# x1's transposes ahead of the value products, a third bank for the FFN's chunks, two GpSimd sums later

## The diff under test

- TensorE: both transposes of x1 come directly behind the keys and write the two `hidden` banks, where they wait for the last tanh of the previous FFN. Both value tiles follow.
- The third FFN chunk writes `work` bank 1, free once the keys are copied. From chunk 3 on the `hidden` banks take turns again; chunks 3 and 4 wait for the tanh three chunks back, where each waited for the one two back.
- Both transposes of probabilities come after chunk 6.
- VectorE: both sums with the output product come before the last norm's sums; the rest `x1T_lo` is made ahead of both value copies.
- GpSimd: `res2` is started before `x_gamma`; `x_gamma` (and so `res1` for the next step, which follows it) waits for the gate of FFN chunk 3. The last norm's small operations come before them.
- SyncE: the loads of swapped values are issued ahead of `x_in`, which waits for `x_gamma`.

```diff
--- before.py
+++ after.py
@@ -173,7 +173,8 @@
         work = ctx.enter_context(nc.psum_tensor("work", [P, 4, 512], F32))
         hidden = ctx.enter_context(nc.psum_tensor("hidden", [P, 2, 512], F32))
         y = ctx.enter_context(nc.psum_tensor("y", [P, 2, 512], F32))
-        wide = work[:, 0:2, :].rearrange("p b n -> p (b n)")[:, 0:KC * STEP]
+        wide = hidden[:, :, :].rearrange("p b n -> p (b n)")[:, 0:KC * STEP]
+        up = [hidden[:, 0, 0:STEP], hidden[:, 1, 0:STEP], work[:, 1, 0:STEP], *(hidden[:, (c - 1) % 2, 0:STEP] for c in range(3, FC))]
         scored = [b.rearrange("p b (h n) -> p b h n", n=NODES) for b in (y[:, :, 0:ROWS_OF * NODES],
                                                                           work[:, 2:4, 0:ROWS_OF * NODES])]
         mixed = [work[:, 2 * t:2 * t + 2, 0:KC * NODES].rearrange("p g (k n) -> p g k n", n=NODES) for t in range(TILES)]
@@ -297,13 +298,12 @@
                     for m in range(late):
                         load_late(m)
                 if a is not None:
+                    for t in range(TILES):
+                        swap_values(a, t)
                     sp.wait_ge(x_gamma_done.sem, x_gamma_done.upto(a - 1))
                     sp.wait_ge(consts, 3)
                     sp.dma_start(x_in[:, :, :], x.rearrange("(s t p) d -> s p t d", t=TILES, p=P)[a])\
                         .then_inc(x_loaded.sem, 16)
-                if a is not None:
-                    for t in range(TILES):
-                        swap_values(a, t)
                 if e is not None:
                     sp.wait_ge(z_normed.sem, z_normed.upto(e))
                     sp.wait_ge(consts, 3)
@@ -380,9 +380,8 @@
                     pe.wait_ge(k_copied.sem, k_copied.upto(a, 0))
                 token_major(work[:, 2 + t, 0:D], xT_hi, xT_lo, t, WV).then_inc(v_ready.sem, 1)
 
-            def transpose_x1(f, a):
-                if a is not None:
-                    pe.wait_ge(k_copied.sem, k_copied.upto(a))
+            def transpose_x1(f):
+                pe.wait_ge(h_tanh.sem, h_tanh.upto(f - 1))
                 for t in range(TILES):
                     pe.wait_ge(x1_done.sem, x1_done.upto(f, t))
                     for k in range(KC):
@@ -411,12 +410,10 @@
                                                kT[features, c, tokens], start=(n == 0), stop=(n == len(parts) - 1))
                 mm.then_inc(s_ready.sem, 1)
 
-            def transpose_probs(a, f, t):
+            def transpose_probs(a, t):
                 pe.wait_ge(s_scaled.sem, s_scaled.upto(a, t))
                 if t == 1:
                     pe.wait_ge(s_biased.sem, s_biased.upto(a, 1))
-                elif f is not None:
-                    pe.wait_ge(x1T_left.sem, x1T_left.upto(f))
                 else:
                     pe.wait_ge(k_copied.sem, k_copied.upto(a))
                 for j in range(PAIRS):
@@ -424,7 +421,9 @@
                                       prob[:, t, 2 * j:2 * j + 2, :].rearrange("p h n -> p (h n)"), idn[:, :])
                 mm.then_inc(pT_ready.sem, 1)
 
-            def contexts(a):
+            def contexts(a, f):
+                if f is not None:
+                    pe.wait_ge(h_tanh.sem, h_tanh.upto(f, 2))
                 for t in range(TILES):
                     pe.wait_ge(pT_copied.sem, pT_copied.upto(a, t))
                     pe.wait_ge(v_swapped[t].sem, v_swapped[t].upto(a))
@@ -448,13 +447,17 @@
                                                    start=(not last and c == 0), stop=(last == 1 and c == KC - 1))
                         mm.then_inc(c_ready.sem if last else c_half.sem, 1)
 
-            def hidden_chunk(f, c):
+            def hidden_chunk(f, c, a):
                 if c == 0:
                     pe.wait_ge(w_left, PIECES_FIRST + PIECES_LATE)
                     pe.wait_ge(x1T_rounded.sem, x1T_rounded.upto(f))
                     pe.wait_ge(x1T_left.sem, x1T_left.upto(f))
-                pe.wait_ge(h_tanh.sem, h_tanh.upto(f, c - 2))
-                product(hidden[:, c % 2, 0:STEP],
+                if c == 2:
+                    if a is not None:
+                        pe.wait_ge(k_copied.sem, k_copied.upto(a))
+                elif c > 2:
+                    pe.wait_ge(h_tanh.sem, h_tanh.upto(f, c - 3 if c < 5 else c - 2))
+                product(up[c],
                         (lambda k: w1_hi[:, k, c * P:(c + 1) * P], lambda k: w1_lo[:, k, c * P:(c + 1) * P]),
                         (lambda k: x1T_hi[:, k, :], lambda k: x1T_lo[:, k, :]), range(KC)).then_inc(h_ready.sem, 1)
 
@@ -477,25 +480,24 @@
                 if a is not None:
                     queries(a, f)
                     keys(a, f)
+                if f is not None:
+                    transpose_x1(f)
+                if a is not None:
                     values(a, 0)
-                if f is not None:
-                    transpose_x1(f, a)
-                if a is not None:
                     values(a, 1)
                     scores(a, 0)
                     scores(a, 1)
                 for c in range(FC):
                     if f is not None:
-                        hidden_chunk(f, c)
+                        hidden_chunk(f, c, a)
                         if c >= LAG:
                             down(f, c - LAG, a)
                     if a is not None:
-                        if c == 5:
-                            transpose_probs(a, f, 0)
                         if c == 6:
-                            transpose_probs(a, f, 1)
+                            transpose_probs(a, 0)
+                            transpose_probs(a, 1)
                         if c == 8:
-                            contexts(a)
+                            contexts(a, f)
                 if f is not None:
                     for c in range(FC - LAG, FC):
                         down(f, c, a)
@@ -571,9 +573,9 @@
             def tanh_chunk(f, c):
                 act.wait_ge(h_ready.sem, h_ready.upto(f, c))
                 act.wait_ge(h_gate.sem, h_gate.upto(f, c - 2))
-                act.activation(half[:, c % 2, :], hidden[:, c % 2, 0:STEP], ACT.Identity,
+                act.activation(half[:, c % 2, :], up[c], ACT.Identity,
                                bias=col[:, C_B1 + c:C_B1 + c + 1], scale=0.5)
-                act.activation(tanh[:, c % 2, :], hidden[:, c % 2, 0:STEP], ACT.Tanh,
+                act.activation(tanh[:, c % 2, :], up[c], ACT.Tanh,
                                bias=col[:, C_B1 + c:C_B1 + c + 1], scale=0.5).then_inc(h_tanh.sem, 1)
 
             def round_chunk(f, c):
@@ -782,11 +784,9 @@
             def body(i, a, f, e, n):
                 if f is not None:
                     add_output(f, 0)
+                    add_output(f, 1)
                 if e is not None:
                     last_sum(e, 0)
-                if f is not None:
-                    add_output(f, 1)
-                if e is not None:
                     last_sum(e, 1)
                 if a is not None:
                     query_pieces(a, 1)
@@ -795,11 +795,10 @@
                     finish_x1(f, 1)
                 if e is not None:
                     last_moments(e)
+                if f is not None:
+                    left_x1T(f)
                 if a is not None:
                     copy_values(a, 0)
-                if f is not None:
-                    left_x1T(f)
-                if a is not None:
                     copy_values(a, 1)
                     bias_scores(a, 0)
                     softmax_peak(a, 0)
@@ -887,12 +886,14 @@
             def body(i, a, f, e, n):
                 if f is not None:
                     rms(f, sq1, power1, scale1, rms1)
-                    add_gamma(f)
                     start_res2(f)
-                if a is not None:
-                    start_res1(a)
                 if e is not None:
                     last_norm(e)
+                if f is not None:
+                    pool.wait_ge(h_gate.sem, h_gate.upto(f, 3))
+                    add_gamma(f)
+                if a is not None:
+                    start_res1(a)
                 if f is not None:
                     rms(f, sq2, power2, scale2, rms2)
```

More of the change, by code:

```diff
@@ L797, in body @@
                     last_moments(e)
-                if a is not None:
-                    copy_values(a, 0)
                 if f is not None:
@@ L802, in body @@
                 if a is not None:
+                    copy_values(a, 0)
                     copy_values(a, 1)
@@ L889, in body @@
                     rms(f, sq1, power1, scale1, rms1)
+                    start_res2(f)
+                if e is not None:
+                    last_norm(e)
+                if f is not None:
+                    pool.wait_ge(h_gate.sem, h_gate.upto(f, 3))
                     add_gamma(f)
-                    start_res2(f)
                 if a is not None:
                     start_res1(a)
-                if e is not None:
-                    last_norm(e)
                 if f is not None:
```

## The computation

```python
q = split_heads(x @ wq + bq)
k = split_heads(x @ wk + bk)
v = split_heads(x @ wv + bv)
scores = jnp.einsum('bhqd,bhkd->bhqk', q, k) * scaling
scores = scores + attn_bias[:, None, :, :]
attn = jax.nn.softmax(scores, axis=-1)
ctx = jnp.einsum('bhij,bhjd->bhid', attn, v)
ctx = ctx.transpose(0, 2, 1, 3).reshape(b, n, d)
attn_out = ctx @ wo + bo
x = _rmsnorm(x + attn_out, alpha1, gamma1)
ff = jax.nn.silu(x @ w1 + b1) @ w2 + b2
x = _rmsnorm(x + ff, alpha2, gamma2)
return x
...
x = _layernorm(x + _L0_gnn_ref(...))
x = _layernorm(x + _L1_gnn_ref(...))
```

## Baseline

| what | before |
|---|---|
| time, median of 3 | 2344.55 us |
| the profiled execution, time / span | 2347.73 / 2345.9 us |
| TensorE busy, whole span | 2239.2 us, 95% |
| VectorE / ScalarE / GpSimd busy | 1597.1 / 1137.4 / 638.7 us |
| TensorE busy within 600 to 1200 us | 596.50 us of 600, clock 1.00 |
| VectorE busy within 600 to 1200 us | 403.31 us of 600 |
| GpSimd busy within 600 to 1200 us | 115.86 us of 600 |
| mean of a hidden product, x1T_lo with w_hi | 280 ns |
| mean of a hidden product, x1T_hi with w_hi (a chunk's first is of this kind) | 294 ns |

### Profiler output for the unedited kernel

How to read it: one execution, slowest core, us unless ns; L and a number is a source line. 1 busy time by engine, 2 the same in 40 slices (tenths; PEclk the granted TensorE clock), 3 DMA queues, 4 the chain that set the end, 5 groups by cost and what they waited for, 6 DMA issues and landing times. The chain is left out here.

```text
span 2345.9 us, 62386 instructions
## 1 busy us (share of the span) xinstructions
PE 2239.2 (95%) x21760; PEld 2113.3 (90%) x21760; DVE 1597.1 (68%) x3586; ACT 1137.4 (48%) x2748; POOL 638.7 (27%) x868
## 2 busy tenths in 40 slices
PE   4999999999999999999999995799999999999995
PEld 4999999999999999999999995688889888988884
DVE  5766766766766766767766764577777777777774
ACT  4555555555555555555555553334334333433342
POOL 0212212212212212212212111144444434444443
PEclk7999999999999999999999998799999999999997
DMA  5111111111111111111111102223222322322221
GB/s 182 36 36 35 41 36 35 41 36 35 41 37 36 39 41 37 35 42 35 35 42 35 35 29 76 72 69 96 76 75 82 92 76 75 89 82 76 75 85 56
DMA packets 118086, 133.88 MB, mean 57 GB/s; under 512 B 36128, under 2 KB 114336, under 8 KB 117792
## 3 DMA queue, kind: packets, MB, share of 16 engines
q1 hardware_dynamic: 118048, 133.39, 19.6%
HBM read 70.43 MB, written 25.17 MB: 41 GB/s over the span
## 5 line engine op out<-in xcount | busy, mean ns | idle before, releaser
L1130 PE MATMUL g_banks<-g_w_hi,g_hT_hi 128*128 128x384 f32 x1152 | 405.7, 352 | 13.0 <-issue 11.6
L1130 PE MATMUL g_banks<-g_w_lo,g_hT_hi 128*128 128x384 f32 x1152 | 391.3, 340 | 0.0
L1130 PE MATMUL g_banks<-g_w_hi,g_hT_lo 128*128 128x384 f32 x1152 | 390.9, 339 | 0.0
L748 DVE SCALAR_TENSOR_TENSOR gate<-tanh,half 128x256 f32<-128x256 f32 x384 | 162.9, 424 | 331.1 <-ACT tanh L576 329.2
L337 PE MATMUL hidden<-x1T_hi,w_hi 128*128 128x256 f32 x1152 | 338.8, 294 | 2.1 <-DVE x1T_lo L740 2.1
L574 ACT ACTIVATE half<-hidden,col 128x256 f32<-128x256 f32 x384 | 183.1, 477 | 306.5 <-PE hidden L337 303.1
L337 PE MATMUL hidden<-x1T_hi,w_lo 128*128 128x256 f32 x1152 | 324.1, 281 | 0.0
L337 PE MATMUL hidden<-x1T_lo,w_hi 128*128 128x256 f32 x1152 | 322.1, 280 | 0.0
L851 POOL TENSOR_SCALAR power<-power 128x2 f32<-128x2 f32 x64 | 14.2, 222 | 1055.9 <-ACT squares L562 1055.9
L470 PE MATMUL y<-w_hi,h_lo 128*128 128x384 f32 x768 | 259.3, 338 | 0.0
L470 PE MATMUL y<-w_hi,h_hi 128*128 128x384 f32 x768 | 258.9, 337 | 0.0
(11 more groups left out here) (142 smaller groups left out, 5255.5 us busy)
## 6 DMA issues: line engine op xcount, KB each, us to landing
g_acc<-g_itself SPq DMA_DIRECT2D x256, 96.0 KB, 2.1
xT_in<-in_xT SPq DMA_DIRECT2D x32, 384.0 KB, 3.1
x_in<-in_x SPq DMA_DIRECT2D x32, 384.0 KB, 3.0
scratch<-scratch SPq DMA_DIRECT2D x128, 96.0 KB, 2.1
mid<-normed SPq DMA_DIRECT2D x32, 384.0 KB, 2.7
g_m_in<-mid SPq DMA_DIRECT2D x32, 384.0 KB, 3.3
g_m_res<-mid SPq DMA_DIRECT2D x32, 384.0 KB, 3.7
out<-g_result SPq DMA_DIRECT2D x32, 384.0 KB, 2.5
```

Source lines behind the costliest of these rows:

```text
L748: dve.scalar_tensor_tensor(out=gate[:, c % 2, :], in0=tanh[:, c % 2, :], scalar=1.0, in1=half[:, c % 2, :], op0=ALU.add, op1=ALU.mult).the ...
L1130: mm = pe.matmul(banks[:, 3 + n % 3, 0:D], x[:, k, t * P:(t + 1) * P], w[:, r + k, :], start=(q == 0), stop=(q == len(terms) - 1))
```

## Forecast, written ahead of the run

TensorE bounds the first block's loop (busy 596.50 us within 600 to 1200 us). Gains of 0.27 + 0.16 + 0.09 = 0.52 us less about 0.15 give 0.37 us a pass, 11 us over 30 passes: 2333 us, range 2325 to 2343.

## Measured

Run time went down by 0.53%.

The changed kernel takes 2332.33 us, the median of 5 runs (2329.86 to 2334.87), against 2344.55 us before (5 runs by now, 2342.95 to 2347.54). The ratio is 0.9947, 95% interval 0.9936 to 0.9957: faster by 12.2 us. The prediction said 2333 us. The profiled execution took 2332.24 us. The loop's pass takes 43.787 us before, so 600 to 1200 us hold 13.7 passes, and the first block's last matmul starts at 1449.0 us; the 42.8 us and the 1400 us given ahead are too low.

What follows compares the result with a forecast made beforehand.

Steps and rivals of the forecast that it cites:

- the scores' wait: Second tile's scores wait for VectorE's value copy: 3.5 us in 13 passes, 0.27 us a pass, to be won.
- the third chunk's: Third FFN chunk waits for the first tanh, whose bank it reuses: 2.1 us, 0.16 us a pass, to be won.
- the saved interruption: One interruption of the FFN by transposes falls away; first product behind one takes 0.37 us against 0.28: about 0.09 us.
- new waits: Small new TensorE waits, x1 for the transposes and first chunk's rest for the first down product: about 0.15 us a pass lost.
- x1 comes in time: Early transposes behind the keys: x1's second tile done near 717.5 us, wanted near 717.8, so it just fits.
- the reordered sums: VectorE's sums in new order start the scaling of x1 about 0.5 us later, against 1.57 us regained by moving x_gamma.
- held-up gate: Inside the FFN the two moved sums hold up some gate or softmax operation; down products run three chunks behind, VectorE has slack.

## Afterwards

### Why the prediction was right, and which term was not

**The time.** 2333 us was predicted and 2332.33 measured, against 2344.55 before. The sum was 0.37 us a pass; the trace shows 0.387. It was taken over 30 passes where 31 hold both steps, so 11 us were forecast and 12.0 come out. That the sum is so near is in part luck, since its terms missed to both sides: the scores' wait gave 0.32 us for 0.27 forecast and the third chunk's 0.23 for 0.16, the saved interruption about 0.02 for 0.09, and the 0.15 set against new waits was met by 0.15 at the first down product. The value products with x1's transposes became 0.026 us longer, for which no term stood and no cause was sought.

**Main cause: the value copy ahead of the second tile's scores no longer stands behind x1T_lo.** The loop is bound by TensorE, so only its hand-overs could be won. In the kernel before, x1's transposes came between the two value tiles, so VectorE was making x1T_lo just when the second value tile was ready to be copied: the copy started 0.37 us behind its product, and the second scores waited for it. In the changed kernel it starts 0.04 us behind. The prediction priced this at 0.27 us, the recorded wait; start to start of the scores it was 0.317 us a pass, 9.8 us in 31 passes. With the transposes put back between the value tiles and x1T_lo between the value copies the time went from 2332.33 to 2340.51 us, and the recorded wait came back at 0.27 us a pass; the first scores' stretch was 0.314 us longer again, the whole pass 0.283. The scores still start 0.15 us behind the end of the copy, before and after, so the hand-over itself has stayed.

**The third bank** was priced at 0.16 us, the recorded wait of the third FFN chunk for the first tanh. Start to start the third chunk won 0.23 us, but the first down product, which needs the rest of the first chunk from VectorE, lost 0.15 of it: it starts 0.07 us late and takes 0.083 us longer (so the first four chunks, which count up to its start, show 0.168). The prediction had put 0.15 us for such new waits and named this one. With the chunk back in the old bank the pass was 0.083 us longer and the kernel took 2335.21 us: the net of the bank is 2.6 us of 12.

**One interruption less in the FFN** is the term that was furthest off: 0.09 us was forecast from the longer first product behind a transpose (0.37 us against a mean of 0.28). The runs show 0.02 us between the two kernels' traces (2.997 against 2.978 us for the stretch) and nothing in the pass when that part alone was undone (43.400 us both ways, 2333.34 us). The long product does fall away, but eight transposes in a row take 0.789 us where twice four took 0.707. The rows of the kernel before and of the changed one show where these 0.08 us are:

```profile
733.17 0.60 PE L423 MATMUL work<-idn,scratch 128*128 128x128 f32 x4
733.52 0.37 PE L337 MATMUL hidden<-x1T_hi,w_hi 128*128 128x256 f32 x1
733.73 0.28 PE L337 MATMUL hidden<-x1T_lo,w_hi 128*128 128x256 f32 x1
```

```profile
642.77 1.03 PE L420 MATMUL work<-idn,scratch 128*128 128x128 f32 x8
643.57 0.36 PE L337 MATMUL hidden<-x1T_hi,w_hi 128*128 128x256 f32 x1
643.77 0.28 PE L337 MATMUL hidden<-x1T_lo,w_hi 128*128 128x256 f32 x1
```

A transpose takes 0.27 us, so the fourth starts at 733.50 and the eighth at 643.53; one starts 0.109 us behind the other, but the product starts only about 0.03 us behind the last transpose. The interruption pays 0.09 us for the long product behind it and gets 0.08 back by this early start. The forecast charged the first and not the second.

**x1 comes in time.** The prediction said that GpSimd's x_gamma made VectorE's first scaling of x1 take 2.18 us in place of 0.61, and that x1 would be ready in time for the early transposes once that sum had moved, with 0.3 us to spare for the second tile. That was right, with more room: both tiles of x1 are ready 0.23 us before the first transpose starts and 0.56 us before the second tile's. The forecast had the reordered sums start the scaling 0.5 us later; counted from the start of the queries it began only 0.13 us later (3.86 against 3.73 us). Left in its old place, x_gamma made the scaling take 1.57 us in the changed kernel, TensorE paid 0.500 us a pass and the time was 2349.04 us. Moved alone in the kernel before, it brought nothing (2345.68 us against 2344.20, interval 0.9996 to 1.0015). So the sum's move wins no time; it is what lets the transposes' move win it. The order of VectorE's output sums and the last norm's was not undone by itself. In the Trainium skill's "SBUF — State Buffer", section "Who interferes with whom", a VectorE instruction with two SBUF inputs contends with a GpSimd instruction that reads SBUF, and one with at most one SBUF input does not, outside the two-port modes. The trace agrees: beside x_gamma the reduction with one input kept its 0.68 us, and the gate of two SBUF operands took 1.53 us in place of 0.42.

```profile
638.09 1.86 POOL L876 TENSOR_TENSOR x_gamma<-x_in,row 128x768 f32<-128x768 f32 x1 [9.26 <-DVE gate L750]
638.10 0.68 DVE L712 TENSOR_REDUCE share<-scratch 128x8 f32<-128x512 f32 x1
...
638.70 1.53 DVE L750 SCALAR_TENSOR_TENSOR gate<-tanh,half 128x256 f32<-128x256 f32 x1
...
639.62 0.34 PE L473 MATMUL y<-w_hi,h_hi 128*128 128x384 f32 x1
```

These are rows of the changed kernel's timeline inside the FFN. The held-up gate (638.70) costs TensorE nothing, as was forecast: the chunk's down product behind it starts in step at 639.62, since it uses an older chunk.

**The hidden banks** were a step that the prediction passed over. With the transposes early but in their old banks, they waited for the last copy of the keys, 0.797 us a pass was lost, and the kernel took 2355.10 us. The early place, the free banks and the late x_gamma are one change in three parts: without either of the other two the first is a loss.

### What to carry to other kernels

When one engine is dense, look for what still makes it wait, and then at what its producer does at that moment: here VectorE was at work on x1T_lo, and starting that earlier, by moving TensorE's own transposes, cleared the way. Price a removed wait by the distance from start to start of the engine's stretches, and look at the next hand-over at once, as much of a removed wait may come back there (0.15 of 0.23 us here). A move that shows no gain alone (2345.68 us) can be the condition of one that does (2349.04 us without it, 2332.33 with it), so test parts by undoing them in the new kernel as well as by adding them to the old.

### What the runs showed of the hardware that was not expected

- A recorded TensorE wait is less than what it costs. The second scores' 0.27 us went with 0.317 us of start-to-start time: the record counts from the end of the last matmul, and without the wait the next one starts 0.05 us before that end (630.09 against 630.14 us in the changed kernel). At the third FFN chunk a recorded 0.16 us went with 0.23: its first matmul was also longer (0.38 against 0.28 us) and the next one started 0.22 us later in place of 0.12.
- Fp32 transposes of 128x128 in a row start 0.109 us apart, and a product behind them starts about 0.03 us behind the last one but takes 0.37 us in place of 0.28. So four between products take 0.35 us, eight 0.79, and joining two groups of four saved nothing (43.400 us a pass both ways).
- TensorE's busy share hides the gain: within 600 to 1200 us it rose only from 596.50 to 600.00 us, 0.6%, while the pass became 0.88% shorter. The weight loads' busy time in the same stretch rose from 582.90 to 588.35 us, 0.93%. With the third chunk back in its old bank, a pass 0.083 us longer, TensorE showed the same 600.00 us and the weight loads 587.30. In the Trainium skill's "Perfetto Trace Analysis", section "Identifying the Most-Contended Engine", matmul busy time is called a poor measure of how near a kernel is to its limit, and the share of weight loads a better one; these numbers agree.
